# A fused state-space mixer and squared-ReLU feed-forward block on one core: transposes from f32, decay logs in one product, the square on ScalarE, and another order of a round's pieces

## The chip, the cores and the metric

The kernel runs on one core of a Trainium2 chip. Its engines are TensorE (PE in the profile, with its weight loads as PEld), VectorE (DVE), ScalarE (ACT), GpSimd (POOL) and SyncE (SP), which only issues DMAs here. The metric is the device time of one launch in microseconds (us).

## The reference

The input is 16 sequences of 512 tokens with 256 features. Each goes through two blocks with a residual around each.

```python
# mixer (per sequence; 8 heads of 64, state of 128)
zxbcdt = layernorm(x) @ in_proj_w.T                 # z 512 | xBC 768 | dt 8
xBC = silu(conv1d(xBC, 4 taps, causal) + conv_b)    # x 512 | B 128 | C 128
dt = softplus(dt + dt_bias);  dA = exp(dt * A)
h = h * dA_t + x_t * dt_t * B_t                     # a scan over the tokens
y = h @ C_t + D * x
y = norm_w * y * rsqrt(mean(y*y) + eps) * silu(z)
x = x + y @ out_proj_w.T
# feed-forward
h = bitlinear(layernorm(x), w_fc) + gate * (xn @ v.T @ fast_b.T @ u.T)
r = max(h, 0)
x = x + bitlinear(r * r, w_proj)                    # 256 -> 1024 -> 256
```

## The kernel before

All of a sequence's data stays in the on-chip memory. The five engines run programs of their own, each in the order in which the code issues its instructions, and meet only through semaphores; nothing reorders them. Sequence `s` passes through the mixer in round `s`, and in the same round the feed-forward part of sequence `s - 1` is done, piece by piece between the mixer's pieces (`round_` of each engine). The first projections, the norm and the step sizes of sequence `s + 1` also stand at the end of round `s`. There are 16 rounds; round 0 has no feed-forward part but prepares weights (the hooks, `prepare`), rounds 1 to 15 are alike but for the last one's missing successor, and `finish` does the last feed-forward part.

A sequence is cut into `NC` = 4 chunks `c` of 128 tokens. The scan is done per chunk as products:

- `project(s, k)`: ten pieces of the input projection, each 6 products of 512 columns (`three`: every f32 operand is held as a high and a low half-precision part, and high·high, high·low and low·high are summed). `conv` on DVE adds three taps per channel tile, `conv_init` and `conv_silu` on ACT stand ahead of it and behind.
- `decay_logs(s, q, c, g)`: for chunk `c` and four heads `g`, a 128x512 tile of differences of the cumulated decay logs, with -30000 above the diagonal. ACT takes the exponential (`decay_matrix`), DVE multiplies by the products B·C (`weigh`, `Gm`), and `intra` multiplies by x. Rows of the sums reach TensorE by `cum_rows`, one transpose, and two copies on DVE (`dt_steps` 23 and 24, `cT` and `ncT`).
- `state`, `inter`, `from_state`, `next_state`, `decay_state`, `add_skip`: the state between chunks. `y_sum` gives a chunk's y.
- `square` (ACT), `rms` (POOL), `gated` (DVE) norm and gate y into `yg`. Then `gate_high` (ACT, `ygh`), `gate_low` (POOL, `ygl`), `gate_transpose` (PE, eight half-precision transposes), `gate_copy` (ACT, `ygT`), `out_product` (PE), `residual` (DVE).
- The second norm per chunk: `moments`, `stats2`, `norm2`, then `high2` (ACT), `low2` (POOL), `transpose2` (PE), `copy2` (ACT).
- The feed-forward part: `up(s, q, j)` for eight tiles `j` of the hidden layer, `relu` (ACT, from the PSUM bank into `r`), `relu_square` (DVE, from the bank and `r` into `r2`, and only then is the bank free), `relu_high` (ACT), the low part on POOL for six tiles (`relu_low`) and on DVE for two, and `down(s, c)`.

PSUM has eight banks, so that most pieces wait for a bank: `proj_banks` are shared by projections, `d_banks` (decay logs) and the bank of `up`, and `ps_t0`, `ps_t1` by all transposes and the output product.

Of the kernel before, what the change touches and what calls it, by code (L numbers as in the profile page):

```python
# [24 lines left out]
ALU = mybir.AluOpType  # L25
# [21 lines left out]
NLP = NJ - 2  # L47
# [3 lines left out]
FLOOR = -104.0  # L51
# [15 lines left out]
DVE_MX_WO, DVE_MXD_WO, DVE_WO, DVE_SUMS, DVE_DN, DVE_WEFF, DVE_MX_UP, DVE_MXD_UP, DVE_LOW_UP, DVE_ALL = 25, 27, 41, 34, 43, 67, 69, 71, 79, 85  # L67


def build(nc, u, in_proj_w, conv_w, conv_b, dt_bias, A_log, D, norm_w, out_proj_w,  # L70
          fast_b, w_fc, w_proj, lr_u, lr_v, gate, out):
    S = u.shape[0]
    with ExitStack() as ctx:
# [18 lines left out]
        def half(b, n):  # L92
# [52 lines left out]
        cT = sb("cT", [NR, 2, P], BF16)  # L145
        ncT = sb("ncT", [NR, 2, P], BF16)
# [18 lines left out]
        ygh = sb("ygh", [P, 2, DI], F16)  # L165
        ygl = sb("ygl", [P, 2, DI], F16)
# [1536 lines left out]
```

## Time and profile before

| | |
|---|---|
| median of three runs | 1173.97 us (1173.67 to 1175.34) |
| the profiled execution's own time | 1175.66 us |
| its span in the trace | 1173.9 us |
| busy, share of the span | PE 89%, PEld 59%, DVE 81%, ACT 61%, POOL 54% |
| the chain that ended last, by engine | DVE 53%, ACT 18%, POOL 10%, PE 9%, issue 8% |
| mean granted clock of TensorE | 0.981 |
| a round in the middle of the run | 67.6 us |

"Busy" merges the spans of an engine's instructions; a TensorE instruction's span is longer than the time until the next one can start. "Issue" is time in which nothing that the profile shows was waited for. The profiled execution took 1.7 us more than the median.

### The profile page before, as it was taken

To read this page: it belongs to the slowest core of one execution; us is meant where nothing else is said; L and a number is where in the kernel's file an instruction comes from. 1 tells how busy PE (TensorE), PEld (TensorE's weight loads), DVE (VectorE), ACT (ScalarE), POOL (GpSimd) and SP (SyncE) were. 2 spreads that over 40 slices of the span, in tenths; PEclk is the share of its full clock that TensorE was granted. 3 is DMA by queue.
4 is the path that set the end of the run, shared out by engine and by line. 5 is a ranking of instruction groups with operands and counts; after the bars stand their busy time and mean duration, and the time that the engine had idled before them with its cause. 6 is when DMAs were issued, how large, how long until landed. Compare 5 with 4: busy or idle time off the path is not lost.

```text
span 1173.9 us, 20456 instructions
## 1 busy us (share of the span) xinstructions
PE 1046.5 (89%) x7541; PEld 687.4 (59%) x7541; DVE 952.6 (81%) x1989; ACT 716.2 (61%) x1265; POOL 638.7 (54%) x894
## 2 busy tenths in 40 slices
PE   4687899999999999989999999998999999999977
PEld 3264465565656566565656656565665656565653
DVE  7878789787888978788887978797897879788742
ACT  3654665748475674847566584757657484765633
POOL 6553274654637375564737465473746646373653
PEclk9997899999999999999999999999999999999988
DMA  6000000000000000000010100000010000000000
GB/s 174 1 1 1 19 6 32 1 16 22 10 28 6 32 1 21 17 11 28 5 33 1 37 1 10 28 6 32 6 33 1 11 28 10 28 6 15 1 19 18
DMA packets 24675, 22.16 MB, mean 19 GB/s; under 512 B 5352, under 2 KB 24064, under 8 KB 24576
## 3 DMA queue, kind: packets, MB, share of 16 engines
q1 hardware_dynamic: 24576, 20.84, 5.7%
q8 instruction: 61, 1.00, 0.4%
q14 instruction: 38, 0.31, 0.1%
HBM read 12.45 MB, written 8.39 MB: 18 GB/s over the span
## 4 chain that ended last, share of the span: by engine, by line
DVE 53%; ACT 18%; POOL 10%; PE 9%; issue 8%; DMA 1%; DVEq 0%; POOLq 0%; SPq 0%
DVE acc L971 15%; PE ps_f L1327 4%; ACT r L629 4%; DVE r L1047 4%; DVE xn L1039 3%; ACT ysq L610 3%; DVE yb L1009 3%; DVE xn L889 3%; ACT rT L633 2%; DVE dtw L936 2%; DVE Mb L981 2%; POOL hd L389 2%; DVE yg L1020 2%; DVE rT L1051 2%; ACT L602 2%
## 5 line engine op out<-in xcount | busy, mean ns | idle before, releaser
L424 POOL TENSOR_TENSOR rT<-r,rT 128x512 f16<-128x512 f32 x96 | 112.1, 1169 | 135.3 <-ACT rT L633 134.4
L1327 PE MATMUL ps_f<-xn2T,w_up 128*128 128x512 f16 x474 | 116.8, 383 | 22.8 <-DVE r L1047 22.1
L1426 PEld LDWEIGHTS ps_y<-tok,Mb 128*128 128x128 f32 x1024 | 126.0, 194 | 15.5 <-issue 8.2
L1047 DVE SCALAR_TENSOR_TENSOR r<-ps_f,r 128x512 f32<-128x512 f32 x79 | 54.0, 683 | 87.7 <-ACT r L629 51.7
L1426 PE MATMUL ps_y<-tok,Mb 128*128 128x64 f32 x1024 | 122.9, 274 | 0.0
L408 POOL TENSOR_TENSOR ygl<-yg,ygh 128x512 f16<-128x512 f32 x64 | 73.9, 1154 | 88.1 <-ACT ygh L614 88.1
L1327 PE MATMUL ps_t<-w_o,ygT 128*128 128x256 f16 x768 | 96.0, 275 | 28.2 <-DVE tok L995 24.8
L618 ACT ACTIVATE x2h<-xn 128x256 f16<-128x256 f32 x64 | 26.5, 415 | 129.2 <-DVE xn L1039 129.2
L1327 PEld LDWEIGHTS ps_t<-w_o,ygT 128*128 128x128 f16 x768 | 71.9, 100 | 52.2 <-DVE tok L995 33.6
L1488 PE MATMUL ps_f<-w_dn,rT 128*128 128x256 f16 x768 | 93.3, 276 | 2.8 <-ACT rT L633 2.3
L633 ACT ACTIVATE rT<-r 128x512 f16<-128x512 f32 x128 | 80.3, 628 | 17.1 <-DVE r L1047 17.1
L1327 PEld LDWEIGHTS ps_f<-xn2T,w_up 128*128 128x128 f16 x474 | 43.9, 98 | 79.7 <-DVE r L1047 33.3
L610 ACT ACTIVATE ysq<-yb 128x512 f32<-128x512 f32 x64 | 40.1, 627 | 79.4 <-DVE yb L1009 79.4
L1488 PEld LDWEIGHTS ps_f<-w_dn,rT 128*128 128x128 f16 x768 | 75.1, 99 | 15.3 <-DVE r L1047 2.7
L1020 DVE SCALAR_TENSOR_TENSOR yg<-yb,rv,sz 128x512 f32<-128x512 f32 x64 | 61.5, 961 | 23.1 <-POOL rv L404 23.1
L597 ACT ACTIVATE ygT<-ps_t 128x1024 f16<-128x1024 f16 x64 | 64.6, 1009 | 21.1 <-PE ps_t L1448 21.1
L614 ACT ACTIVATE ygh<-yg 128x512 f16<-128x512 f32 x64 | 40.2, 628 | 60.3 <-DVE yg L1020 60.3
L396 POOL TENSOR_TENSOR ti<-ti,tok 128x512 f32<-128x512 f32 x48 | 69.0, 1437 | 12.7 <-DVE ti L1000 12.7
L420 POOL TENSOR_TENSOR x2l<-xn,x2h 128x256 f16<-128x256 f32 x64 | 42.8, 669 | 59.2 <-ACT x2h L618 59.2
L1327 PE MATMUL ps_proj<-xn2T,w_up 128*128 128x512 f16 x294 | 72.4, 383 | 0.6 <-DVE r L1047 0.6
L971 DVE SCALAR_TENSOR_TENSOR acc<-ps_d,cwu,acc 128x511 f32<-128x511 f32 (+2 forms) x96 | 70.8, 737 | 0.0
L971 DVE SCALAR_TENSOR_TENSOR acc<-ps_proj,cwu,acc 128x511 f32<-128x511 f32 (+2 forms) x96 | 70.3, 732 | 0.1
(277 smaller groups left out, 2850.5 us busy)
## 6 DMA issues: line engine op xcount, KB each, us to landing
x_sb<-in_L_attn_u SPq DMA_DIRECT2D x16, 512.0 KB, 3.9
out<-ob SPq DMA_DIRECT2D x64, 128.0 KB, 1.7
tok<-in_L_attn_in_proj_w SPq DMA_DIRECT2D x1, 1280.0 KB
rT<-in_L_ffn_w_fc SPq DMA_DIRECT2D x1, 1024.0 KB, 7.9
rT<-in_L_ffn_w_proj SPq DMA_DIRECT2D x1, 1024.0 KB, 10.1
raw_out<-in_L_attn_out_proj_w SPq DMA_DIRECT2D x1, 512.0 KB, 5.4
raw_u<-in_L_ffn_u SPq DMA_DIRECT2D x1, 64.0 KB, 9.7
tok<-in_L_attn_in_proj_w SPq DMA_DIRECT2D x1, 8.0 KB
```

Of the source, the lines that this page charges most:

```text
L396: nc.gpsimd.tensor_tensor(ti2[:, :], ti[:, :], XD[:, c % 2], ALU.add).then_inc(ti2_done, 1)
L408: nc.gpsimd.tensor_tensor(ygl[:, c % 2], yg[:, c % 2], ygh[:, c % 2], ALU.subtract).then_inc(ygl_done, 1)
L424: nc.gpsimd.tensor_tensor(rT[:, LO, j], r2[:, j % 2], rT[:, HI, j], ALU.subtract).then_inc(rl_done, 1)
L597: nc.scalar.activation(ygT[:, c % 2].rearrange("p a b t -> p (a b t)"), half(ps_t[1], 2 * DI), ACT.Copy).then_inc(yT_copied, 1)
L610: nc.scalar.activation(ysq[:, :], yb[:, c % 2], ACT.Square, accum_out=ssq[:, c:c + 1]).then_inc(ssq_done, 1)
L633: nc.scalar.activation(rT[:, HI, j], r2[:, j % 2], ACT.Copy).then_inc(rh_done, 1)
L971: V.scalar_tensor_tensor(acc[:, (k + a) % 4, d:T], proj_banks[PROJ.index(("c", m)) % NPB][:, 0:T - d], cwu[:, m, 3 - d:4 - d], acc[:, (k + ...
L1020: V.scalar_tensor_tensor(yg[:, c % 2], yb[:, c % 2], rv[:, 2, c:c + 1], sz[:, c], ALU.mult, ALU.mult).then_inc(yg_done, 1)
L1047: V.scalar_tensor_tensor(r2[:, j % 2], bank[:, :], 0.0, r[:, j % 2], ALU.max, ALU.mult).then_inc(r2_done, 1)
L1327: i = mm(ps, lhs(wp, xp, k), rhs(wp, xp, k), start=(a == 0 and k == 0), stop=(a == 2 and k == kk - 1))
L1426: i = mm(ps_y[:, h * HD:(h + 1) * HD], Mb[:, 2 * (c % 2) + h // 4, h % 4, :], Xdt[:, c % 2, h * HD:(h + 1) * HD], start=True, stop=True)
L1488: i = mm(down_banks[c][:, 0:DM], rT[:, part, j, c * P:(c + 1) * P], w_dn[:, j, :], start=(part == HI and j == 0), stop=(part == LO and j = ...
```

## The change

Five things are changed together.

1. The decay logs become one product each. Its weights (`sums_w`) hold, per chunk, 24 rows of the cumulated sums (three bf16 parts for 8 heads), 12 rows that pick the chunk, and 64 rows of ones for the mask; its moving operand (`sums_r`) holds -1 in each head's rows, the same sums laid out along the tokens in rows 24 to 35, and -30000 in the 64 rows of the mask, which works in pairs of tokens. `cum_rows` makes four small transposes, ACT copies them (`sum_rows`), and SP writes them to a DRAM tensor and reads them back in another layout (`decay_rows`). Steps 23 and 24 on DVE are gone. The one element of each pair that this mask leaves is taken out of `Gm` (`g_mask` on DVE; `Gm` was a plain copy on ACT), and `FLOOR`, the least decay log of a token, is -88.5 instead of -104, so that its exponential with the other sign stays finite.
2. `yg` and `xn2` are transposed as f32 (four and two transposes instead of eight and four); the high part is then taken from PSUM by ACT and the low part from PSUM by DVE, straight into `ygT` and `xn2T`.
3. The square of the ReLU is an ACT instruction on `r`; `up` waits for `r_done`, not for `r2_done`.
4. All eight low parts of the squares are on POOL.
5. The pieces of a round stand in another order on every engine.

```diff
+            def decay_rows(s):
+                sp.wait_ge(rows_done, at(s, 1, 0))
+                sp.dma_start(sums, sums_w[0:NR, :, :].rearrange("p c t -> p (c t)")).then_inc(rows_saved, 16)
+                sp.wait_ge(rows_saved, (s + 1) * 16)
+                if s:
+                    sp.wait_ge(d_mm, at(s - 1, 2 * NC, 2 * NC - 1))
+                for a in range(3):
+                    sp.dma_start(sums_r[NR + a * NC:NR + (a + 1) * NC, :, :],
+                                 sums[a * NH:(a + 1) * NH, :].rearrange("h (c t) -> c h t", c=NC)).then_inc(rows_loaded, 16)
...
+            decay_rows(0)
+            decay_rows(1)
...
+                        if c == NC - 1:
+                            decay_rows(s + 2)
                         store(s, c)
...
+            def sum_rows(s):
+                act.wait_ge(dt_mm2, at(s, 2, 1))
+                if s:
+                    act.wait_ge(d_mm, at(s - 1, 2 * NC, 2 * NC - 1))
+                else:
+                    act.wait_ge(prep_pool, POOL_PICK)
+                nc.scalar.activation(sums_w[0:NR, :, :].rearrange("p c t -> p (c t)"), half(ps_t[0], 2 * 512).bitcast(BF16)[0:NR, 0:NC * P],
+                                     ACT.Copy).then_inc(rows_done, 1)
...
+            def relu_square(s, j):
+                act.wait_ge(r_done, at(s, NJ, j))
+                if j >= 2:
+                    act.wait_ge(rl_done, at(s, NJ, j - 2))
+                nc.scalar.activation(r2[:, j % 2], r[:, j % 2], ACT.Square).then_inc(r2_done, 1)
...
+            def g_mask(s):
+                dve.wait_ge(g_mm, at(s, 1, 0))
+                V.tensor_tensor(Gm[:, :, :], ps_t[1][:, :].rearrange("p (c t) -> p c t", c=NC),
+                                tri[:, :].unsqueeze(1).to_broadcast([P, NC, P]), ALU.mult).then_inc(g_done, 1)
...
+            def gate_low(s, c):
+                dve.wait_ge(yTh_done, at(s, NC, c))
+                V.tensor_tensor(ygT[:, c % 2, LO].rearrange("p b t -> p (b t)"), ps_t[1][:, :],
+                                ygT[:, c % 2, HI].rearrange("p b t -> p (b t)"), ALU.subtract).then_inc(yT_copied, 1)
...
+            def low2(s, q, c):
+                dve.wait_ge(x2Th_done, at(s, NC, c))
+                V.tensor_tensor(xn2T[:, q, LO, :, c * P:(c + 1) * P],
+                                ps_t[1][:, 0:KD * P].rearrange("p (b t) -> p b t", b=KD),
+                                xn2T[:, q, HI, :, c * P:(c + 1) * P], ALU.subtract).then_inc(x2T_copied, 1)
...
-                    elif k == 23:
-                        dve.wait_ge(dt_mm2, at(s, 2, 1))
...
-                rows = pick[:, c * NH + 4 * g:c * NH + 4 * g + 4, :]
-                for h in range(4):
-                    mm(d_banks[g][:, h * P:(h + 1) * P], pick[:, c * NH + 4 * g + h, :], cT[:, q], start=(h == 0), stop=False)
-                mm(d_banks[g][:, :], identb[:, :], above[:, :, :].rearrange("p h t -> p (h t)"), start=False, stop=False)
-                mm(d_banks[g][:, :], ncT[:, q], rows.rearrange("k h p -> k (h p)"), start=False, stop=True).then_inc(d_mm, 1)
+                mm(d_banks[g][:, :], sums_w[:, c, :], sums_r[:, 4 * g:4 * g + 4, :].rearrange("k h t -> k (h t)"),
+                   start=True, stop=True).then_inc(d_mm, 1)
...
-                pe.wait_ge(ygh_done, at(s, NC, c))
-                pe.wait_ge(ygl_done, at(s, NC, c))
...
+                pe.wait_ge(yg_done, at(s, NC, c))
+                for m in range(DI // P):
+                    i = tr(ps_t[1][:, m * P:(m + 1) * P], yg[:, c % 2, m * P:(m + 1) * P], ident[:, :])
...
-                    pe.wait_ge(r2_done, at(s, NJ, j - 1 if j < 3 else j - 2))
+                    pe.wait_ge(r_done, at(s, NJ, j - 1 if j < 3 else j - 2))
```

TensorE at the start of a round, before: the transposes of the last chunk's `ygh` and `ygl`, a projection, the output product of that chunk (`ps_t<-w_o,ygT`), a projection, the transposes for the second norm.

```order
L1448 MATMUL ps_t<-ident,ygh 128x128 x4
L1448 MATMUL ps_t<-ident,ygl 128x128 x4
L1327 MATMUL ps_y<-xnT,w_in 128x512 x6
L1327 MATMUL ps_t<-w_o,ygT 128x256 x12
L1327 MATMUL ps_i<-xnT,w_in 128x512 x6
L1462 MATMUL ps_t<-ident,x2h 128x128 x2
L1462 MATMUL ps_t<-ident,x2l 128x128 x2
```

The same place now:

```order
L1473 MATMUL ps_t<-ident,yg 128x128 x4
L1356 MATMUL ps_y<-xnT,w_in 128x512 x6
L1356 MATMUL ps_i<-xnT,w_in 128x512 x6
L1356 MATMUL ps_t<-w_o,ygT 128x256 x12
L1484 MATMUL ps_t<-ident,xn 128x128 x2
L1356 MATMUL ps_proj<-w_in,xnT 128x512 x6
```

The output product stands behind two projections instead of one, and the transposes read the f32 tiles.

VectorE at the end of a round, before: the last chunk's y (`yb`), three steps of the step sizes, its gated product (`yg`), the first taps of the next sequence's convolution (`acc`), then residual and moments of another chunk.

```order
L1009 TENSOR_TENSOR yb<-ps_y,ti 128x512
L940 SCALAR_TENSOR_TENSOR dt_<-dtw 128x32
L942 TENSOR_TENSOR dtw<-dt_,a_neg 128x32
L944 TENSOR_SCALAR dtw<-dtw 128x32
L1020 SCALAR_TENSOR_TENSOR yg<-yb,rv,sz 128x512
L971 SCALAR_TENSOR_TENSOR acc<-ps_proj,cwu,acc 128x511
L971 SCALAR_TENSOR_TENSOR acc<-ps_d,cwu,acc 128x511
L946 COPY dtw<-ps_t 128x32
L948 TENSOR_TENSOR dtw<-ps_t,dtw 128x32
L1057 TENSOR_TENSOR ot<-ps_f,dn_bc 128x256
L950 CAST cp<-dtw 128x4x8
L1025 SCALAR_TENSOR_TENSOR x<-ps_t,u_out,x_sb 128x256
```

Now the last rows of a round and the first two of the next:

```order
L1064 BN_AGGR mv<-st 128x2
L1081 TENSOR_TENSOR ot<-ps_f,dn_bc 128x256
L1073 TENSOR_TENSOR xn2T<-ps_t,xn2T 128x2x128
L1044 SCALAR_TENSOR_TENSOR yg<-yb,rv,sz 128x512
L990 SCALAR_TENSOR_TENSOR acc<-ps_proj,cwu,acc 128x510
L990 SCALAR_TENSOR_TENSOR acc<-ps_d,cwu,acc 128x510
L990 SCALAR_TENSOR_TENSOR acc<-ps_proj,cwu,acc 128x509
L990 SCALAR_TENSOR_TENSOR acc<-ps_d,cwu,acc 128x509
L1081 TENSOR_TENSOR ot<-ps_f,dn_bc 128x256
L990 SCALAR_TENSOR_TENSOR acc<-ps_proj,cwu,acc 128x511
L1049 TENSOR_TENSOR ygT<-ps_t,ygT 128x512
```

The gated product of the last chunk stands at the very end, and the low part of its transpose (`ygT<-ps_t,ygT`) behind four taps, a scaling of the feed-forward's result (`ot`) and a fifth tap.

ScalarE in the middle of a round, before: ReLUs (`r<-ps_f`), high parts (`rT<-r`), exponentials of the decay logs (`ps_d<-ps_d`) and the copy of the next sequence's norm (`xh`).

```order
L629 ACTIVATE r<-ps_f,u_relu 128x512
L602 ACT_TABLE_LOAD
L602 ACTIVATE ps_d<-ps_d 128x512
L602 ACTIVATE ps_proj<-ps_proj 128x512
L633 ACTIVATE rT<-r 128x512
L629 ACTIVATE r<-ps_proj,u_relu 128x512
L629 ACTIVATE r<-ps_f,u_relu 128x512
L633 ACTIVATE rT<-r 128x512
L552 ACTIVATE xh<-xn 128x1024
L633 ACTIVATE rT<-r 128x512
```

The same place now:

```order
L639 ACTIVATE r<-ps_f,u_relu 128x512
L645 ACTIVATE r<-r 128x512
L620 ACT_TABLE_LOAD
L620 ACTIVATE ps_d<-ps_d 128x512
L639 ACTIVATE r<-ps_f,u_relu 128x512
L649 ACTIVATE rT<-r 128x512
L565 ACTIVATE xh<-xn 128x1024
L645 ACTIVATE r<-r 128x512
L639 ACTIVATE r<-ps_proj,u_relu 128x512
L624 ACTIVATE hst<-ps_i 128x512
L649 ACTIVATE rT<-r 128x512
L645 ACTIVATE r<-r 128x512
```

Each hidden tile has three instructions on ScalarE (`r<-ps_f`, `r<-r`, `rT<-r`), and the copy of the first chunk's state (`hst<-ps_i`), for which the product `inter` of chunk 1 waits, stands behind four of them and `xh`.

## Rows read from the trace of the kernel before

**Rows 1.** Two rounds: length, busy PE, PEld, DVE, ACT, POOL, clock, DMA.

```profile
502.33:570.00 67.67, 62.82 (x468) 41.39 (x467) 57.13 (x120) 43.08 (x75) 37.97 (x54) 1.00 0.05 17
570.00:637.60 67.60, 62.83 (x468) 41.39 (x466) 57.07 (x120) 43.08 (x75) 37.80 (x54) 1.00 0.06 17
```

**Rows 2.** TensorE in order of time: start, length (us), the piece, count.

```profile
531.00 0.23 PE L1348 MATMUL ps_t<-identb,cp 128*96 128x128 bf16 x1
...
550.35 0.39 PE L1400 MATMUL ps_d<-cT,pick 96*128 96x128 bf16 x4
...
550.58 0.38 PE L1401 MATMUL ps_d<-above,identb 128*128 128x512 bf16 x1
...
550.80 0.38 PE L1402 MATMUL ps_d<-pick,ncT 96*128 96x512 bf16 x1
...
551.02 0.38 PE L1400 MATMUL ps_proj<-cT,pick 96*128 96x128 bf16 x4
...
551.68 0.60 PE L1415 MATMUL ps_t<-ident,xc 128*128 128x128 f32 x4
```

**Rows 3.** TensorE later in that round: `ygh` transposes and what follows `ygl`'s.

```profile
568.49 0.40 PE L1448 MATMUL ps_t<-ident,ygh 128*128 128x128 f16 x4 [0.43 <-ACT xnT L557]
...
568.94 1.08 PE L1440 MATMUL ps_i<-tok,Bt 128*128 128x512 f32 x2
```

**Rows 4.** Groups of instructions in both rounds: busy us, mean ns, idle before.

```profile
L424 POOL TENSOR_TENSOR rT<-r,rT 128x512 f16<-128x512 f32 x12 | 14.0, 1171 | 16.3 <-ACT rT L633 16.2
...
L633 ACT ACTIVATE rT<-r 128x512 f16<-128x512 f32 x16 | 10.1, 628 | 2.3 <-DVE r L1047 2.3
...
L408 POOL TENSOR_TENSOR ygl<-yg,ygh 128x512 f16<-128x512 f32 x8 | 9.2, 1154 | 11.3 <-ACT ygh L614 11.3
...
L597 ACT ACTIVATE ygT<-ps_t 128x1024 f16<-128x1024 f16 x8 | 8.1, 1009 | 2.4 <-PE ps_t L1448 2.4
...
L1051 DVE TENSOR_TENSOR rT<-r,rT 128x512 f16<-128x512 f32 x5 | 7.5, 1532 | 0.0
...
L1047 DVE SCALAR_TENSOR_TENSOR r<-ps_f,r 128x512 f32<-128x512 f32 x10 | 6.8, 682 | 10.4 <-ACT r L629 5.8 <-POOL rT L424 4.6
...
L981 DVE TENSOR_TENSOR Mb<-ps_d,Gm 128x512 f32<-128x512 f32 x8 | 5.5, 685 | 2.3 <-ACT ps_d L602 2.3
...
L614 ACT ACTIVATE ygh<-yg 128x512 f16<-128x512 f32 x8 | 5.0, 628 | 7.2 <-DVE yg L1020 7.2
...
L622 ACT ACTIVATE xn2T<-ps_t 128x512 f16<-128x512 f16 x8 | 4.7, 588 | 1.3 <-PE ps_t L1462 1.3
...
L618 ACT ACTIVATE x2h<-xn 128x256 f16<-128x256 f32 x8 | 3.3, 415 | 16.5 <-DVE xn L1039 16.5
...
L1057 DVE TENSOR_TENSOR ot<-ps_f,dn_bc 128x256 f32<-128x256 f32 x6 | 2.5, 414 | 0.0
...
L593 ACT ACTIVATE Gm<-ps_t 128x512 f32<-128x512 f32 x2 | 1.2, 597 | 0.3 <-PE ps_t L1387 0.3
```

**Rows 5.** Waits of TensorE in both rounds: us in total, times, longest.

```profile
PE ps_f L1327 <- DVE r L1047: 2.9, 4, 1.3
...
PE ps_t L1343 <- ACT ygT L597: 2.6, 2, 1.4
...
PE ps_t L1327 <- DVE tok L995: 2.5, 4, 1.1
...
PE ps_t L1448 <- ACT xnT L557: 0.9, 2, 0.4
```

**Rows 6.** VectorE in order of time: two taps of the convolution.

```profile
539.69 0.74 DVE L971 SCALAR_TENSOR_TENSOR acc<-ps_i,cwu,acc 128x511 f32<-128x511 f32 x1
...
540.35 0.74 DVE L971 SCALAR_TENSOR_TENSOR acc<-ps_d,cwu,acc 128x511 f32<-128x511 f32 x1
```

**Rows 7.** DMA issues over the run: count, size, median us to landing.

```profile
out<-ob SPq DMA_DIRECT2D x64, 128.0 KB, 1.7
...
raw_u<-in_L_ffn_u SPq DMA_DIRECT2D x1, 64.0 KB, 9.7
```

More of the change, by code:

```diff
@@ L481, in _ @@
             input_stats(0)
-            pick_rows(0)
+            for a in range(3):
+                head_rows(a)
             input_low(0)
-            pick_rows(1)
             pool.wait_ge(prep_dve, DVE_P2_IN)
@@ new lines, in round_ @@
+                gate_high(s, 1)
+                if nxt:
+                    dt_exp_abs(s + 1)
+                square(s, 2)
+                high2(s, q, 0)
+                if nxt:
+                    conv_init(s + 1, 0)
+                hook(2)
+                hook(3)
+                gate_high(s, 2)
+                square(s, 3)
+                if nxt:
+                    conv_init(s + 1, 1)
+                    decays(s + 1, p)
+                hook(4)
+                high2(s, q, 1)
+                if nxt:
+                    conv_init(s + 1, 2)
+                    sum_rows(s + 1)
@@ new lines, in round_ @@
+                next_state(s, 1)
+                gated(s, 0)
+                y_sum(s, 1)
+                weigh(s, 2, 0)
+                skip(s, q, 2)
+                gate_low(s, 0)
+                weigh(s, 2, 1)
+                gated(s, 1)
+                hook(2)
+                residual(s, q, 0)
+                if ffn:
+                    down_scale(s - 1, 0)
+                moments(s, q, 0)
+                moments_sum(s, q, 0)
+                weigh(s, 3, 1)
+                if nxt:
+                    dt_steps(s + 1, p, 0, 2)
@@ new lines, in round_ @@
+                hook(3)
+                gated(s, 2)
+                if nxt:
+                    dt_steps(s + 1, p, 7, 8)
+                low2(s, q, 0)
+                if nxt:
+                    dt_steps(s + 1, p, 8, 10)
+                from_state(s, q, 3)
+                if nxt:
+                    dt_steps(s + 1, p, 10, 11)
+                residual(s, q, 1)
+                if ffn:
+                    down_scale(s - 1, 1)
+                gate_low(s, 2)
+                moments(s, q, 1)
@@ new lines, in round_ @@
+                if ffn:
+                    up(s - 1, p, 7)
+                state(s, 1)
+                if nxt:
+                    pe.wait_ge(xhT_copied, at(s + 1, 1, 0))
+                    input_transpose(s + 1, LO)
+                hook(1)
+                intra(s, 1)
+                inter(s, 2)
+                if nxt:
+                    pe.wait_ge(xlT_copied, at(s + 1, 1, 0))
+                if not nxt:
+                    pe.wait_ge(g_done, at(s, 1, 0))
+                gate_transpose(s, 0)
```

634 lines of the change are left out of this document (282 added, 352 removed).

## The prediction, made before the changed kernel ran

> **What bounds the kernel now.** I read the busy times by stretch first, in the middle of the run, where one round is like the next. A round lasts 67.6 us, and TensorE is busy for 62.8 of it, VectorE for 57.1, ScalarE for 43.1 and GpSimd for 38 [rows 1]. The chain of waits runs mostly over VectorE, but that chain counts what was late at each hand-off; in length it is TensorE that has 4.8 us left and VectorE that has 10.5. So a round is TensorE's work plus about 4.8 us in which it waits. The granted clock is 1.00 in both rounds, and I take it to stay there.
>
> Next I read whom TensorE waits for [rows 5], in two rounds together: 2.9 us for the square of the ReLU on VectorE before it may reuse a bank of `up`; 2.6 for ScalarE's `ygT` ahead of the cumulating product; 2.5 for VectorE's `tok` ahead of the output product; 0.9 for ScalarE's `xnT` ahead of a gate transpose. That is 8.9 of the 9.6 us. Per round: 1.45, 1.3, 1.25 and 0.45.
>
> **TensorE's work.** A decay-log piece takes 0.67 us from its start to the next one's (550.35 to 551.02), of which each 512-column product holds the engine 0.22 (550.58, 550.80, 551.02) and the four narrow ones 0.23 [rows 2]. After the change there is one 512-column product, 0.22. Eight pieces a round: 8 x 0.45 = 3.6 us less. `cum_rows` goes from one narrow transpose to four; one of its kind costs about 0.06 (0.23 for four, above), so 0.2 more. The gate's transposes were eight in half precision, 0.45 us from 568.49 to the next piece at 568.94 [rows 3]; now they are four in f32. Four f32 transposes show a span of 0.60 (551.68), which outlasts its hold on the engine by about as much as a 512-column product's 0.38 outlasts 0.22, so 0.44 [rows 2]: no difference, nor for the second norm's two against four. Sum: 3.4 us less, 59.4 us of TensorE's work a round.
>
> **The other engines.** VectorE loses eight squares of 0.68, two low parts of 1.53 [rows 4] and two copies of 96x128, each between nothing and the 0.41 of a 256-column piece, so 0.2: 8.9 us. It gains four `gate_low`, one `g_mask` and four `low2`. The trace shows none of the three. What is nearest is a product of one PSUM and one SBUF operand over 512 columns, 0.685, and over 256, 0.414. The far end is the low part that it now makes from two SBUF tiles, 1.53 [rows 4]. I take the near ones, because the new pieces read PSUM as those do: 5 x 0.68 + 4 x 0.41 = 5.1 us. VectorE then has 57.1 - 8.9 + 5.1 = 53.3 us.
>
> ScalarE loses four copies of 1.01, four of 0.63, four of 0.42, four of 0.59 and the copy of `Gm`, 0.60: 11.2 us. It gains eight squares (0.63, by the SBUF-to-SBUF copies), four high parts from PSUM (0.60), four of half that width (0.42) and `sum_rows` (0.60): 9.7 us. It ends at 41.6 us [rows 4]. The order shows one table load at the first SiLU and one at the first exponential of a round, as before, so no load is added. GpSimd gives up four low parts of 1.15 and four of half the width and takes two more of 1.17 [rows 4]; it has less to do than before. All three stay below TensorE's 59.4 us.
>
> **TensorE's waits.** The 1.45 us for the square goes: the bank is now free after the ReLU, whose successor, the square, hides beside the next products. The 0.45 goes with the shorter gate chain: `yg` went through ScalarE (0.63) and GpSimd (1.15) before its transposes and through ScalarE (1.01) behind them; now only ScalarE (0.60) and VectorE (0.68) follow [rows 4], 1.5 us less for each chunk. The 1.3 for the cumulating product stays: its bank comes free earlier, but the step sizes that it reads now stand behind more pieces on VectorE (three moments, a residual and the low part of chunk 2). The 1.25 for the output product stays, as that piece still waits for `tok`.
>
> Two waits are new. At the start of a round the output product of the last chunk waits for `gate_low`, and on VectorE there are, from the moment `yg` is done, four taps of the convolution at 0.66 (539.69 to 540.35 [rows 6]), a scaling of 0.41, a fifth tap and the low part itself, 0.68: 4.4 us. TensorE has the transposes, 0.44, and two projections of six products, 2 x 1.3, to fill them: 3.0. It waits about 1.3 us; and behind the output product stand the transposes of the second norm and three projections. In the middle of a round `inter` of chunk 1 waits for ScalarE's state copy, which stands behind the 512-wide pieces of three hidden tiles and `xh`; I put 0.3 on this, between nothing (TensorE has an `up`, a state product and a decay piece ahead of it) and the 0.9 that I get when I add ScalarE's pieces one behind the other.
>
> So the idle time is 4.8 - 1.45 - 0.45 + 1.3 + 0.3 = 4.5 us, and a round 59.4 + 4.5 = 63.9 us, 3.7 less than now.
>
> **The transfer through DRAM.** It is new, twice a round in a row: a write, a wait on SP for its landing, then three reads. Its stores' nearest row lands in 1.7 us, the slowest small load in 9.7 [rows 7]: 3.4 to 19.4 us for the trip. TensorE does not need the rows before the first decay log, and from `cum_rows` to that is 19.35 us now (531.00 to 550.35 [rows 2]), about 17 with the shorter pieces. I take a value near the low end, since the slow rows are from the start, when many loads are under way at once, and cost it at nothing. What is queued behind SP's wait is the last store of a sequence and the load of the sequence after next; both have several us. If the cover were gone, each us beyond 17 would be one us a round.
> The Trainium skill, "DMA: Bandwidth & Descriptors" (Anatomy of one DMA), puts the fixed cost of one DMA at about 2 us, most of it the receipt from the target's memory. By it the trip would be about 4 us, an estimate from that page, and the sum would stay as it is, while by the trace's slowest load a round would lose 2.4 us. The store's 1.7 us agrees with the page; no row of before shows a write followed by a read of the same place.
>
> **The sum.** Rounds 1 to 15 have both parts: 15 x 3.7 = 55.5 us. Round 0 waits for the preparation of weights rather than for TensorE, so I give it nothing. In `finish` the last gate chain is 1.5 us shorter and the last second norm by about as much, while a hidden tile needs three pieces of ScalarE (0.63 or more each) where there were two; together 2 us less. 1175.7 of the profiled execution less 57.5 is 1118. The median of the runs is 1.7 below that execution, so 1116.
>
> **The rivals.**
> The waits move (chance 0.17). VectorE and TensorE alternate all through the second half of a round, and VectorE's free time stays what it was only if every hand-off in the new order fits. If the two new waits come at their full size (1.3 and 0.9) and each of the four chunks' `gate_low` holds the output product by 0.3 us more, the idle time is 6.3, a round 65.7, and the run about 1144. For it: the long row of VectorE pieces above. Against it: the chain per chunk is shorter by 1.5 us.
>
> The waits vanish too (0.14). If VectorE's 53.3 us and the earlier banks leave only 2 us of waiting, a round is 61.4 us and the run 1175.7 - 15 x 6.2 - 2 - 1.7 = 1079. For it: ScalarE and GpSimd leave the gate's chain, and no bank waits for a square. Against it: the 1.25 and 1.3 of [rows 5] have reasons that the change leaves.
>
> VectorE's new pieces are slow (0.07); this one ends on the other side. If the subtraction from PSUM of a half-precision SBUF tile runs like the low part of now, 1.53, the nine new pieces cost 5 x 0.85 + 4 x 0.6 = 6.7 us more than I took, VectorE has 60 us of work in a row of hand-offs in which it idled 10.5, and a round comes to about 69 us: 1175.7 + 15 x 1.4 - 3.7 = 1193. It decides at 3.7 us a round, or 0.4 for each piece. Against it: `L981` and `L1047` also read PSUM and SBUF, beside a busy GpSimd, and took 0.68.
>
> The transfer is late (0.04): at 19.4 us a round is 66.3, the run 1152; a loss only beyond 20.7 us.
>
> **How the numbers follow.** My forecast has 0.56, with a range of its own from 1100 to 1132; 0.02 is left for what I don't see. Below 1088 lies most of the rival in which waits vanish, above 1150 the two last and some of the first. That leaves out about 0.2, so the range is 1088 to 1150. A measurement tells 0.2% from no change; faster by more than that 0.88, within it 0.03, slower 0.09.
>
> **What would show it.** In the trace after: a round of about 64 us, with TensorE busy 59.4; the decay product once per piece, 0.22 to the next; no wait of `up` on VectorE; a wait of `ps_t<-w_o,ygT` for `ygT`'s low part of about 1.3 us once a round; `gate_low` and `g_mask` at 0.68, `low2` at 0.41; landings of the new DMAs of 2 to 4 us, and nobody waiting for them. A busy time of TensorE far from 59.4 would break the first step; VectorE's new pieces over 1.1 us, or a clock below 1.00 in the middle, the whole.

## The result and the profile after

The changed kernel takes 1043.62 us (median of 4, 1043.25 to 1044.72), the kernel before on the same chip 1173.82 (1173.57 to 1175.34): a ratio of 0.889, 95% interval 0.888 to 0.891. The prediction was 1116 (1088 to 1150), so the sign was right and the size less than half: 130 us where 58 were forecast. The profiled execution took 1043.98 us.

Two rounds from the middle, the view of [rows 1] (columns: the stretch, its length, then busy us and count for PE, PEld, DVE, ACT, POOL, then the granted clock):

```profile
467.87:527.10 59.23, 58.82 (x405) 39.33 (x406) 48.18 (x117) 41.12 (x75) 32.04 (x49) 1.00 0.06 20
527.10:586.35 59.25, 58.84 (x406) 39.38 (x407) 48.19 (x117) 41.13 (x75) 32.07 (x49) 1.00 0.06 20
```

A round is 8.4 us shorter; 15 of them are 126 of the 130 us. TensorE is busy for 58.8 us, 4.0 less, and idle for 0.4, where it was 4.8. VectorE fell from 57.1 to 48.2. None of the four waits of TensorE in [rows 5] is left; this is the whole list of its waits for both rounds:

```profile
PE ps_i L1460 <- ACT hst L624: 0.4, 2, 0.2
```

The new and the changed pieces on VectorE and ScalarE (lines grouped by form; behind the bar busy us and mean ns of one):

```profile
L1049 DVE TENSOR_TENSOR ygT<-ps_t,ygT 128x512 f16<-128x512 f32 x8 | 5.5, 687 | 2.7 <-ACT ygT L615 2.7
L1073 DVE TENSOR_TENSOR xn2T<-ps_t,xn2T 128x256 f16<-128x256 f32 x8 | 3.4, 422 | 0.5
L996 DVE TENSOR_TENSOR Gm<-ps_t,tri 128x512 f32<-128x512 f32 x2 | 1.4, 680 | 0.0
L1068 DVE TENSOR_SCALAR xn<-x,mv,rv 128x256 f32<-128x256 f32 x8 | 3.2, 404 | 0.0
L959 DVE SCALAR_TENSOR_TENSOR dtw<-dtw 128x32 f32<-128x32 f32 x10 | 1.8, 184 | 0.1
L645 ACT ACTIVATE r<-r 128x512 f32<-128x512 f32 x16 | 10.0, 642 | 0.1
```

`gate_low` and `g_mask` (0.69 and 0.68 us) and `low2` (0.42) cost what the prediction took, within 0.01 us. But `norm2` (`L1068`) and a step of the step sizes (`L959`) are shorter with nothing changed in them: 404 and 184 ns, where they took 550 and 484.

The start of a round in time order (start, length). TensorE transposes `yg` of the last chunk, does two projections and then the output product, and VectorE's low part (`L1049`) ends at 536.62, before the output product starts at 537.25. SP writes the rows at 534.89, and their reads follow at 536.31:

```profile
531.67 0.74 DVE L1044 SCALAR_TENSOR_TENSOR yg<-yb,rv,sz 128x512 f32<-128x512 f32 x1
...
534.17 0.66 PE L1473 MATMUL ps_t<-ident,yg 128*128 128x128 f32 x4
534.66 1.46 PE L1356 MATMUL ps_y<-xnT,w_in 128*128 128x512 f16 x6
534.89 0.33 SPq L276 DMA_DIRECT2D sums<-sums_w  x1
535.94 0.68 DVE L1049 TENSOR_TENSOR ygT<-ps_t,ygT 128x512 f16<-128x512 f32 x1
535.96 1.46 PE L1356 MATMUL ps_i<-xnT,w_in 128*128 128x512 f16 x6
536.31 0.96 SPq L281 DMA_DIRECT2D sums_r<-sums  x3
537.25 0.38 PE L1356 MATMUL ps_t<-w_o,ygT 128*128 128x256 f16 x2
```

### The profile page after: what moved, and what is told of

The parts are those of the page before. It is cut to its first block, busy times and chain, and to the rows that moved or that the text cites. A ratio compares the mean times of both kernels' runs of the same rounds, so it can differ in the third digit from the quotient of the medians.

```text
span 1042.3 us, 18414 instructions
## 1 busy us (share of the span) xinstructions
PE 981.0 (94%) x6565; PEld 652.4 (63%) x6565; DVE 811.3 (78%) x1941; ACT 684.9 (66%) x1265; POOL 543.3 (52%) x802
## 4 chain that ended last, share of the span: by engine, by line
PE 55%; ACT 34%; DVE 5%; issue 4%; SPq 1%; POOL 1%; DMA 0%; POOLq 0%; DVEq 0%; ACTq 0%
PE ps_t L1356 9%; PE ps_proj L1356 8%; PE ps_f L1508 8%; ACT r L645 6%; PE ps_y L1454 6%; ACT r L639 5%; ACT rT L649 5%; PE ps_d L1356 4%; PE ps_t L1473 3%; ACT xc L593 3%; ACT xnT L570 3%; PE ps_proj L1508 3%; ACT sz L597 2%; PE ps_y L1356 2%; PE ps_i L1356 2%
## 5 line engine op out<-in xcount | busy, mean ns | idle before, releaser
L431 POOL TENSOR_TENSOR rT<-r,rT 128x512 f16<-128x512 f32 x128 | 147.7, 1160 | 159.4 <-ACT rT L649 158.8
L1454 PE MATMUL ps_y<-tok,Mb 128*128 128x64 f32 x1024 | 126.7, 278 | 0.0
L628 ACT ACTIVATE ysq<-yb 128x512 f32<-128x512 f32 x64 | 41.1, 642 | 100.4 <-DVE yb L1033 100.4
L1005 DVE TENSOR_TENSOR Mb<-ps_proj,Gm 128x512 f32<-128x512 f32 x64 | 43.8, 685 | 79.1 <-ACT ps_proj L620 79.1
L411 POOL TENSOR_TENSOR ti<-ti,tok 128x512 f32<-128x512 f32 x48 | 62.5, 1302 | 49.3 <-DVE ti L1024 49.3
L423 POOL TENSOR_TENSOR rv<-mv,epsb 128x1 f32<-128x1 f32 x64 | 12.1, 190 | 135.8 <-DVE mv L1064 135.8
L437 POOL TENSOR_TENSOR ob<-ot,x 128x256 f32<-128x256 f32 x64 | 46.3, 734 | 66.7 <-DVE ot L1081 59.5
L645 ACT ACTIVATE r<-r 128x512 f32<-128x512 f32 x128 | 79.9, 640 | 0.5
L1014 DVE TENSOR_TENSOR tok<-ps_t,dt_ 128x512 f32<-128x512 f32 x64 | 43.9, 687 | 38.7 <-PE ps_t L1443 38.7
L593 ACT ACTIVATE xc<-acc 128x512 f32<-128x512 f32 x96 | 60.6, 631 | 3.7 <-DVE acc L990 3.5
L620 ACT ACTIVATE ps_proj<-ps_proj 128x512 f32<-128x512 f32 x64 | 38.9, 608 | 36.2 <-PE ps_proj L1429 36.1
```

Source lines behind the costliest of these rows:

```text
L411: nc.gpsimd.tensor_tensor(ti2[:, :], ti[:, :], XD[:, c % 2], ALU.add).then_inc(ti2_done, 1)
L431: nc.gpsimd.tensor_tensor(rT[:, LO, j], r2[:, j % 2], rT[:, HI, j], ALU.subtract).then_inc(rl_done, 1)
L437: nc.gpsimd.tensor_tensor(ob[:, c % 2], ot[:, c % 2], x2[:, q, c], ALU.add).then_inc(ob_done, 1)
L593: nc.scalar.activation(xc[:, CONV_ORDER[k]], acc[:, k % 4], ACT.Silu).then_inc(xc_done, 1)
L645: nc.scalar.activation(r2[:, j % 2], r[:, j % 2], ACT.Square).then_inc(r2_done, 1)
L1014: V.tensor_tensor(Xdt[:, c % 2].rearrange("p (h d) -> p h d", h=NH), xt, dt_[:, q, c].unsqueeze(2).to_broadcast([P, NH, HD]), ALU.mult).th ...
```

## The experiments

Times are medians of 4 runs, ratios to the kernel before on the same chip. Theory 1: the order removed the waits. Theory 2: the pieces did. Theory 3: VectorE, and GpSimd beside it, set the pace. Theory 4: order and pieces pay only together. A round and TensorE's busy time in it ("PE busy") are in us and come from the middle of each profiled run; where two values stand, they are of two rounds in a row.

| kernel | us | ratio (95%) | a round | PE busy |
|---|---|---|---|---|
| a_pieces: all new pieces, old order | 1211.7 | 1.030 to 1.033 | 69.7 | 61.6 |
| b_decay: before + part 1 | 1168.0 | 0.993 to 0.996 | 67.3 | 59.7 |
| b_f32: before + part 2 | 1234.7 | 1.049 to 1.052 | 72.6 | 64.3 |
| b_square: before + parts 3, 4 | 1205.5 | 1.025 to 1.028 | 68.8 | 63.0 |
| o_order: old pieces, new order | 1433.2 | 1.219 to 1.222 | 85.5 | 70.3 |
| o_order2: the same, `g_copy` later | 1376.4 | 1.171 to 1.175 | 80.2, 81.3 | 68.2 |
| n_old_decay: after - part 1 | 1156.7 | 0.983 to 0.987 | 66.7 | 63.5 |
| n_old_decay2: the same, `g_copy` later | 1082.8 | 0.921 to 0.925 | 61.9 | 61.7 |
| n_old_transposes: after - part 2 | 1309.0 | 1.113 to 1.116 | 76.0 | 64.2 |
| n_old_square: after - parts 3, 4 | 1121.5 | 0.953 to 0.956 | 64.8 | 58.8 |
| a_act_moves | 1260.5 | 1.072 to 1.077 | 73.0, 73.8 | 62.1, 63.1 |
| a_act_moves2 | 1249.4 | 1.063 to 1.066 | 73.3, 72.3 | 62.6, 61.8 |
| n_out_early | 1055.4 | 0.898 to 0.900 | 59.9 | 58.9 |
| n_up_square | 1054.4 | 0.897 to 0.899 | 59.9 | 58.6 |
| n_pool_extra | 1065.0 | 0.906 to 0.909 | 60.6 | 58.9 |
| n_trips4 | 1132.4 | 0.963 to 0.966 | 64.8, 65.1 | 60.1 |

### Pieces in the old order

In `a_pieces` each new piece takes the place of the old one that it replaces; `gate_low` stands on VectorE behind the weighing of the chunk after next. The other three take one part each, in the same way. Where a new piece stands in the old order, or an old one in the new, was my choice in all these runs; another placing can give another time.

> All of the changed pieces (decay log as one product, f32 transposes, square on ScalarE, all low parts of the squares on GpSimd), but in the order of the kernel before. Theory 1, the order took the waits away: TensorE has 59 us of work a round but keeps about 4.5 us of waits, a round is 63 to 65 us, the run 1105 to 1135 us (ratio 0.94 to 0.965). Theory 2, the pieces themselves took the waits away (shorter gate chain, banks free earlier, less work on VectorE) and the order adds little: a round under 60.5 us, the run 1043 to 1065 us (ratio under 0.91).

> The kernel before with part 1 alone (decay logs as one product, rows through DRAM, g_mask on VectorE). TensorE loses 3.4 us of work a round. Both theories: if TensorE's work is what sets a round, 15 x 3.4 = 51 us less, 1123 us (ratio 0.956). Theory 3, VectorE's row of hand-offs sets the second half of a round (57 us of work with stretched instructions): TensorE only waits longer, under 15 us less, ratio above 0.987.

> The kernel before with part 2 alone (transposes of yg and xn2 as f32, high part by ScalarE and low part by VectorE from PSUM). VectorE gains 4 x 0.69 + 4 x 0.42 = 4.4 us a round, ScalarE loses 4 us, GpSimd loses 6.7 us. Theory 1: only the 0.45 us wait goes, 5 to 10 us less (ratio 0.99 to 0.996). Theory 2: the shorter chain frees more than the one wait, 20 us or more less (ratio under 0.983). Theory 3: VectorE is nearer to full and the run is no faster or slower, ratio 0.995 to 1.03, unless its own instructions get shorter as GpSimd has less to do.

> The kernel before with parts 3 and 4 alone (square of the ReLU on ScalarE, all eight low parts on GpSimd). VectorE loses 8 x 0.68 + 2 x 1.53 = 8.5 us a round, ScalarE gains 5.1, GpSimd 2.3. Theory 1: the 1.45 us wait for the square goes, 22 us less (ratio 0.981). Theory 3: VectorE's 8.5 us free the other hand-offs too, 40 us or more less (ratio under 0.966). If all parts add up and the order does nothing, the three ratios of the single parts multiply to the changed kernel's 0.889.

Theory 2 falls: all new pieces in the old order are 38 us slower than the kernel before. Theory 1's 1105 to 1135 is missed as well. `b_decay` came out as theory 3 had it: it removes 3.1 us of TensorE's work a round and wins 0.4 us of time, since waits grow, among them the gate transpose's for `xnT` (from 0.4 to 1.3 us), and one for `xh` is new (1.0). `b_f32` missed all ranges given for it, at 1.051 where the slowest was 1.03; so did `b_square`, for which both theories named a gain. TensorE's longest waits in two rounds of `a_pieces` (us in total, times, longest), and two stretches of the first:

```profile
PE ps_t L1323 <- DVE tok L1000: 6.1, 4, 2.3
PE ps_t L1440 <- ACT xnT L560: 2.9, 2, 1.4
PE ps_t L1323 <- DVE ygT L1030: 2.1, 2, 1.0
```

```profile
570.00:580.00 10.00, 7.74 (x47) 4.56 (x45) 4.69 (x6) 9.84 (x18) 8.53 (x10) 1.00 0.00 1
580.00:590.00 10.00, 9.35 (x56) 6.89 (x57) 7.19 (x15) 2.72 (x6) 6.52 (x11) 0.83 0.01 2
```

ScalarE is 98% busy in the first stretch and 27% in the next: three pieces per hidden tile are crowded into one part of the round, and TensorE idles for 2.3 us there. In the next stretch the granted clock is 0.83. The largest waits of the round are another matter, two of the output product for `tok` on VectorE, 2.3 us together. In all a round has 8.1 us of idle time and 2.8 us more of busy time for the same instructions (61.6 against 58.8). The crowd alone does not make the waits. In the changed kernel ScalarE has a stretch that is just as full, and TensorE idles for 0.2 us in it:

```profile
497.00:507.00 10.00, 9.81 (x62) 6.36 (x61) 5.18 (x9) 10.00 (x20) 9.80 (x12) 1.00 0.01 2
```

What differs is which piece stands where in the crowd. In `b_square` a wait of 2.6 us a round for `ygl` is new: GpSimd's two further low parts stand ahead of `gate_low` in my placing.

### Old pieces in the new order

> Part 5 alone: the pieces of the kernel before (decay logs in six products, half-precision transposes with the copies on ScalarE and low parts on GpSimd, squares on VectorE) in the changed kernel's order; a piece that the changed kernel doesn't have stands right ahead of the piece that waits for it, a square right behind its relu's place. Theory 1, the order took the waits away by itself: TensorE's 62.8 us of work and at most 2 us of waits, a round of 63 to 65 us, 1100 to 1135 us (ratio 0.94 to 0.965). Theory 4, order and pieces only fit together: the waits of the kernel before stay or grow as they did when the new pieces stood in the old order, ratio 0.985 or more.

> The changed kernel with part 1 taken back (decay logs in six products, rows by two copies on VectorE, Gm copied by ScalarE). Theory 1: with no waits to hide in, TensorE's 3.4 us more a round are all time: 15 x 3.4 = 51, and no more than 0.5 us of new waits a round, 1090 to 1103 us (ratio to before 0.928 to 0.94). Theory 4: the waits come back too, over 1110 us (ratio over 0.945). For comparison: in the old order the same part gave only 6 us.

> The changed kernel with parts 3 and 4 taken back (square of the ReLU on VectorE from the bank, two low parts on VectorE). TensorE has the same work, ScalarE 5 us less, VectorE 8.5 us more, 56 to 57 of 59. Theory 1: waits for squares up to 0.5 us a round, under 1055 us (ratio under 0.90). Theory 4: VectorE is too full for the order, and the 1.45 us wait for the square and more come back: 1065 us or more (ratio 0.907 or more).

> The changed kernel with part 2 taken back (gate and second norm split into half-precision parts by ScalarE and GpSimd ahead of their transposes, copied by ScalarE behind them). TensorE has the same work, the gate's chain is 1.5 us longer for each chunk, GpSimd has 6.7 us more beside VectorE's short instructions. Theory 1: at most 1 us of waits a round, under 1060 us (ratio under 0.903). Theory 4: the longer chain holds the output product or the cumulating product in each chunk, 2 us a round or more, 1075 us or more (ratio 0.916 or more).

All four came out in theory 4's ranges. Where each fails (waits of TensorE; `n_old_transposes`, `n_old_square` and `n_old_decay`, two rounds each):

```profile
PE ps_t L1500 <- POOL ygl L436: 17.7, 8, 3.1
...
PE ps_t L1514 <- POOL x2l L441: 5.1, 6, 1.3
```

```profile
PE ps_f L1375 <- DVE r L1065: 6.9, 4, 2.0
PE ps_y L1473 <- DVE Mb L988: 2.3, 2, 1.2
```

```profile
PE ps_t L1428 <- ACT xc L575: 5.7, 2, 2.8
```

The new order puts `gate_transpose` so close behind `gated` that the old detour over ScalarE and GpSimd makes it wait about 3 us three times a round. The last list looks different: a single wait, and ScalarE shows its cause. `g_copy` stood right behind `b_copy`, as in the kernel before, but `g_product` now comes later, so ScalarE waits 2.9 us for it, with the SiLUs that TensorE needs queued behind:

```profile
600.43 0.59 ACT L584 ACTIVATE Bt<-ps_t 128x512 f32<-128x512 f32 x1
603.94 0.60 ACT L588 ACTIVATE Gm<-ps_t 128x512 f32<-128x512 f32 x1 [2.93 <-PE ps_t L1398]
```

So I moved that one copy:

```diff
                 b_copy(s)
-                g_copy(s)
...
                     relu_square(s - 1, 1)
+                g_copy(s)
                 decay_matrix(s, 0, 0)
```

> The changed kernel with part 1 taken back, as in the run n_old_decay, but with ScalarE's copy of Gm eight pieces later (right ahead of the first exponential). In n_old_decay TensorE's only wait in a round was 2.85 us for ScalarE's SiLU of the convolution, which stood behind that copy, and the granted clock was 0.80 in the stretch after it. Theory 1 (the order fits these pieces too, the copy was misplaced): the wait and the dip of the clock go, a round is 59.2 + 3.4 = 62.6 us or a little more, 1090 to 1108 us. Theory 4 (the order doesn't fit the old pieces): other waits of 2 us or more take its place, over 1125 us.

> The kernel of o_order (old pieces in the new order) with ScalarE's copy of Gm eight pieces later, the move that took n_old_decay from 1157 to 1083 us. In o_order this copy led to 2.3 us of wait a round for the SiLU of the convolution and a clock of 0.84 in the stretch after; the waits for GpSimd's low parts are 12 us a round and stay. So 2.3 to 4.5 us a round less, 1365 to 1400 us. Theory 1 (only the copy was misplaced, the order fits the old pieces): under 1175 us.

`n_old_decay2` took 1082.8 us, 7 below the lower end of theory 1's range (1090 to 1108) and far from theory 4's: one copy moved is 74 us. I had the copy's price too low, and that of part 1 too high. TensorE has no wait left in it (61.69 busy of 61.92), so this is the price of part 1 by itself where nothing hides it: 2.7 us a round, 39 us. For `o_order2` the expectation of 1365 to 1400 was met too: the copy gave 57 us, and the 9 us a round of waits for `ygl` stay. So the order fits the old decay logs, and does not fit the old transposes.

### Three moves on ScalarE in the old order

```diff
+                if nxt:
+                    input_high(s + 1)
                 if ffn:
                     relu_square(s - 1, 3)
                     relu_high(s - 1, 3)
-                if nxt:
-                    input_high(s + 1)
```

`input_copy(HI)` and `input_copy(LO)` likewise move ahead of the square and high part of tiles 5 and 7.

> All new pieces in the order before, as in a_pieces, with three moves on ScalarE alone: the high part of the next input norm one tile earlier, and its two copies from PSUM each ahead of a square and a high part of the feed-forward. In a_pieces TensorE waited for these three 0.32, 0.85 and 1.43 us a round while ScalarE was 98% busy for 20 us, and the granted clock was 0.83 in the 10 us behind. If these waits are what they seem: 2 us a round and, where the dip goes with them, 2.8 more: 1140 to 1182 us. If ScalarE's crowd only delays something else: less than 10 us below a_pieces, over 1200 us.

The second case came: the run is over 1200 us, and not even below `a_pieces`. The three waits that I aimed at shrank from 2.6 to 0.9 us, and yet the run is 49 us slower. Two others grew: one for the state copy is new (1.0), and that of the first output product for `tok`, 0.6 and 2.3 us in two rounds of `a_pieces`, is 4.1:

```profile
525.04 0.63 ACT L639 ACTIVATE rT<-r 128x512 f16<-128x512 f32 x1
525.75 1.16 POOL L431 TENSOR_TENSOR rT<-r,rT 128x512 f16<-128x512 f32 x1 [1.12 <-ACT rT L639]
526.87 0.19 POOL L415 TENSOR_TENSOR rv<-ssq,epsd 128x1 f32<-128x1 f32 x1
...
537.86 2.53 PE L1323 MATMUL ps_t<-w_o,ygT 128*128 128x256 f16 x11 [4.13 <-DVE tok L1000]
```

The high part of tile 5 is 2.1 us later in the round, GpSimd's low part waits for it, and `rms` of chunk 0 stands behind that low part on GpSimd. I moved that low part behind `rms`:

> The kernel of a_act_moves with one more move, on GpSimd: the low part of hidden tile 5 behind the first chunk's rms, not ahead of it. In a_act_moves ScalarE made the high part of tile 5 2.1 us later in the round, GpSimd's low part stood ahead of rms and waited for it, and everything from the gate of chunk 0 on was 2.1 us later (39.4 to 41.5 us into the round). If that row is the cause: the gate chain is 2 to 4 us earlier, the wait of 4.1 us for the output product falls below 1.5, the dip of the clock to 0.81 shrinks, and the run is below 1200 us, maybe as low as 1140. If not: within 10 us of 1260.

`rms` and `yg` are 2.3 us earlier, but the run won 11 us only, which is nearer to the second case (within 10) than to the first, and the wait is still 3.9. A row of the same kind stands ahead of it: the low part of tile 7 (its high part stands behind the other copy that I moved) is ahead of `add_skip` on GpSimd, whose result `y_sum` of chunk 1 needs:

```profile
527.91 1.16 POOL L431 TENSOR_TENSOR rT<-r,rT 128x512 f16<-128x512 f32 x1 [0.34 <-ACT rT L639]
...
529.03 1.26 POOL L411 TENSOR_TENSOR ti<-ti,tok 128x512 f32<-128x512 f32 x1
530.40 0.69 DVE L1014 TENSOR_TENSOR yb<-ps_y,ti 128x512 f32<-128x512 f32 x1 [1.35 <-POOL ti L411]
```

That this second row is the rest was read from the trace and not tried.

### Single steps of the prediction in the new kernel

`n_out_early` moves the output product, `n_up_square` changes one wait, `n_pool_extra` adds three GpSimd products, `n_trips4` repeats the DRAM trip:

```diff
                 project(s, 3)
-                project(s, 4)
                 if ffn:
                     out_product(s - 1, 3)
+                project(s, 4)
...
-                    pe.wait_ge(r_done, at(s, NJ, j - 1 if j < 3 else j - 2))
+                    pe.wait_ge(r2_done, at(s, NJ, j - 1 if j < 3 else j - 2))
...
                 rms(s, 2)
+                extra(0, 2)
                 add_skip(s, 3)
+                extra(2, 3)
```

> The changed kernel with one move on TensorE: the last chunk's output product stands between the first and the second projection of a round, as in the kernel before, not behind the second. The prediction had this product wait 1.3 us even behind both. By the rows of after, VectorE's low part of that chunk ends 3.9 us after the start of the gate transposes, and the transposes and one projection take 1.9: a wait of 1.5 to 2.2 us a round, and 15 of them, 1058 to 1078 us. If there is slack behind it that takes it up (the transposes of the second norm wait less), under 1050 us.

> The changed kernel, but up waits for the square (r2_done), as in the kernel before, and not for the ReLU. The square is on ScalarE either way. The prediction gave this bank wait 1.45 us a round, 22 us in all. By the rows of after the square stands one to three pieces of ScalarE behind its ReLU, 0.6 to 2 us, where ScalarE is full: theory 1, a wait of 0.5 to 2 us a round, 1050 to 1078 us. If the order has slack at these places: within 0.3%, 1041 to 1047 us.

> The changed kernel with three more GpSimd products of 128x512 a round (of an own tile, the result unused) in gaps of 2.3 and 1.9 us in which GpSimd has nothing to do. Theory 3, a VectorE instruction with all operands in SBUF waits while such a GpSimd instruction runs: the steps at these places stretch from 0.19 to up to 1.0 us, VectorE is 1.5 to 4 us busier a round, and TensorE, which has no idle time, waits 0.3 to 2 us: 1048 to 1075 us. If the two engines don't hold each other up: VectorE as busy as before and the time within 0.3%, 1041 to 1047 us.

> The changed kernel with the trip through DRAM made four times in a row for each sequence (same data). In the profile of after the write is issued at 534.9, its landing is known by 536.3, the reads are issued by 537.0, and the first decay log starts at 549.9. With 2 us for the reads' landing, one trip is about 4 us and ends 11 us before it is needed; four take 16 to 18 us and end 1 to 3 us too late: 15 to 45 us more, 1058 to 1090 us. If four are hidden too (a trip under 3.7 us): 1041 to 1050 us. If a trip takes 6 us or more: over 1150 us.

`n_out_early`: the output product waits 0.65 us a round, and the run is 11.7 us slower. That is less than the 1.5 us and the 1058 expected, for which I had misread the rows of after: the low part ends 2.5 us after the start of the transposes (534.17 to 536.62), not 3.9. `n_up_square`: 1.0 us of waits a round for the square, in two places, and 10.8 us in all, as theory 1 had it. `n_pool_extra` (columns as in the first fence):

```profile
477.49:538.09 60.60, 58.94 (x404) 39.18 (x405) 50.25 (x117) 41.16 (x75) 35.02 (x52) 1.00 0.06 20
```

```profile
530.50 2.04 POOL L443 TENSOR_TENSOR dum<-dum 128x512 f32<-128x512 f32 x2
530.53 1.06 DVE L965 TENSOR_TENSOR dtw<-dtw 128x32 f32<-128x32 f32 x1
531.51 1.57 DVE L1054 SCALAR_TENSOR_TENSOR yg<-yb,rv,sz 128x512 f32<-128x512 f32 x1
```

VectorE has the same instructions and is busy 2.1 us longer: a step of 32 columns takes 1.06 us (0.19 without), until the first GpSimd product is done, and `yg` then 1.57 (0.75). TensorE, which does nothing with GpSimd's extra work, waits 1.3 us more a round, for two results of VectorE that are now late, the low part of the second norm and the step sizes:

```profile
533.56 0.66 PE L1483 MATMUL ps_t<-ident,yg 128*128 128x128 f32 x4 [0.69 <-DVE xn2T L1083]
...
538.09 0.38 PE L1382 MATMUL ps_t<-dtw,tri 128*128 128x32 f32 x2 [0.62 <-DVE dtw L977]
```

The run is 21 us slower, inside theory 3's range.

`n_trips4`: 89 us slower, more than the 45 expected at most. The trips themselves were sized well, 3.65 us from one write to the next (SP's queue):

```profile
512.22 0.33 SPq L278 DMA_DIRECT2D sums<-sums_w  x1
513.63 0.96 SPq L283 DMA_DIRECT2D sums_r<-sums  x3
515.88 0.30 SPq L278 DMA_DIRECT2D sums<-sums_w  x1
...
525.97 0.43 SPq L269 DMA_DIRECT2D x_sb<-in_L_attn_u  x1
```

But the first to be late are not the rows. It is the load of the sequence after next, queued behind SP's waits:

```profile
DVE st L908 <- DMA x_sb<-in_L_attn_u: 12.4, 2, 6.4
```

VectorE waits 6.2 us a round for it with `x_tokens` and `g_mask` behind, and TensorE 4.4.

## Why the prediction was wrong, step by step

**TensorE's waits: this step failed.** It kept 4.5 us a round and 0.4 were left. The 4.1 us are 62 of the 72 us missed.
- The 1.3 us for the output product of the last chunk were miscounted, not only missed. The row of VectorE's pieces "from the moment `yg` is done" was right: `yg` ends at 532.4 and the low part at 536.6, 4.2 us later (4.4 forecast). But TensorE's cover was counted from the transposes, and between `yg` and these stand 1.8 us of other work. With that, 4.8 us cover 4.2, and nothing waits. `n_out_early` confirms it: with one projection (1.3 us) less it waits 0.65.
- The 1.25 for `tok` was kept because "that piece still waits". That names the semaphore and says nothing about when it is posted in the new order. It went: `tok` (`L1019`) ends at 518.4, and the output product behind it starts at 519.39.
- The 1.3 for the cumulating product was kept for another reason, the step sizes behind more pieces of VectorE. The product does stand right behind them now, but does not wait:

```profile
526.68 0.18 DVE L967 TENSOR_SCALAR dtw<-dtw 128x32 f32<-128x32 f32 x1
...
527.01 0.38 PE L1372 MATMUL ps_t<-dtw,tri 128*128 128x32 f32 x2
```

  0.15 us lie between the two. This is where VectorE's shorter steps count: in `n_pool_extra`, where a few of them are stretched again, this product waits 0.6 us.
- The 0.45 for `xnT` went as forecast, but not for the reason given, the shorter gate chain. It is a wait for ScalarE to clear the bank, not for `yg`. `b_f32` has the shorter chain in the old order and keeps it, 0.43 us a round; in the changed kernel, with the new order, it is gone. That term came out right by luck.
- The 1.45 for the square went as forecast, but the bank's early release is worth 1.0 us a round here (`n_up_square`). The wait for the state copy was forecast at 0.3 and is 0.2.

**TensorE's work**: 59.4 forecast, 58.8 measured. Part 1 gives 2.9 (61.7 in `n_old_decay2` against 58.8), not 3.4. The other 1.1 us to [rows 1] are open. The gate's transposes hold TensorE for 0.49 us (534.17 to 534.66) where the eight took 0.45, so they are no part of it; nothing was run to find the rest.

**VectorE**: 53.3 forecast, 48.2 measured. The new pieces were sized right. The 5.1 us are old pieces that got shorter: `L1068` and `L959` above, and the like. That they ran beside long GpSimd pieces before fits the rows of `L932` in the last section, and `n_pool_extra` makes steps long again in this way; it was not counted for each piece. In `a_pieces` VectorE had 51.2, so 3.0 of the 5.1 belong to the order. The prediction took each piece at the mean of a trace in which this contention was included. The rival in which the new pieces are slow had nothing for it.

**ScalarE**: 41.6 forecast, 41.1 measured. The mean was right. It says nothing of single stretches, which are 98% full in `a_pieces` and 100% in the changed kernel.

**The transfer** was costed at nothing, which held: no wait for `rows_loaded`. A trip's 3.65 us (`n_trips4`) lie at the low end of 3.4 to 19.4, and from a write to its reads it took 1.4 us (534.89 to 536.31). The Trainium skill, "DMA: Bandwidth & Descriptors" (Anatomy of one DMA), gives its 2 us of fixed cost for DMAs that GpSimd issues, and here SP issues them. The estimate of about 4 us for a trip that the prediction made from it is near the trace's 3.65. But the cover was wrongly named. Not the 17 us to the decay log decide but the load behind it on SP: three more trips (11 us) made it late by 6.

**The rivals.** "The waits vanish too" (0.14, 1079 us) was the right mechanism, and it still left 2 us of waits. What it had against it was that two waits "have reasons that the change leaves"; the chance should have been larger. The forecast named the order (part 5) only as a source of new waits. By the runs, in the placings tried, it decides the sign: the new pieces in the old order are 3% slower than before, the old pieces in the new order 17% (with the copy placed), both together 11% faster. What the new order cannot do without are the f32 transposes (11% slower with the old ones); with the old decay logs (0.923) or the old squares (0.955) it still gains, so theory 4's "only together" holds for part 2 alone. Theory 3 named the range in which `b_decay` and `n_pool_extra` came out, but not that of `b_f32`. A sum over single parts does not show it: the three ratios of the single parts multiply to 1.073, not to 0.889.

## What to carry to other kernels

Where all engines run their rows in order, a piece's price is not its duration but what it does to the hand-offs of its row: find for each wait when its semaphore is posted in the new order, from one common start on both engines, rather than keep or drop it with its cause. A shorter piece in an unsuited order can cost more than it saves, so change order and pieces together, and when a kernel falls far behind, look for one single instruction that waits with others queued behind it (one copy was 74 us here). What stands behind a waiting DMA in its queue may be the first to be late.

## What the runs showed of the hardware

**VectorE beside GpSimd.** In the kernel before, `L932`, 32 columns from SBUF to SBUF, starts inside a GpSimd product and ends with it; alone it takes 0.19 us:

```profile
517.87 1.00 DVE L932 TENSOR_TENSOR dtw<-dtw 128x32 f32<-128x32 f32 x1
```

```profile
517.66 1.16 POOL L408 TENSOR_TENSOR ygl<-yg,ygh 128x512 f16<-128x512 f32 x1 [2.25 <-ACT ygh L614]
```

`n_pool_extra` produces the same at will. The Trainium skill, "GPSIMD Engine Reference" (Specifications), names a contention on shared SBUF interfaces with VectorE instructions "in a 2-port perf mode or with two SBUF inputs"; the trace agrees for two inputs (`L932`, `L965`), and it adds the size: in these rows the short instruction ends with the GpSimd product that runs beside it. A cast of one SBUF operand does the same in the kernel before: `L954`, whose twin `L977` takes 0.17 us in the changed kernel, starts at 529.65 and takes 0.98, beside a GpSimd product from 529.44 to 530.60.

**The granted clock and the order.** TensorE's busy time for the same instructions was 58.8 us a round in the changed kernel and in `n_old_square` (6.0 us of idle time a round there, no wait over 2.0 us, the clock 1.00), but 60.1 in `n_trips4` (one wait of over 4 us) and 61.6 in `a_pieces`. In `n_old_decay` there is one wait of 2.85 us. It begins in the first stretch below, in which TensorE is busy 5.93 of 8.34 us, and ends 0.4 us into the second. That one has 0.80, a mean between the levels of 1.2 and 2.4 GHz:

```profile
597.97:606.31 8.34, 5.93 (x33) 3.24 (x31) 4.57 (x14) 5.40 (x11) 0.14 (x1) 1.00 0.00 0
606.31:614.64 8.33, 7.83 (x33) 3.80 (x35) 4.66 (x8) 8.07 (x13) 6.22 (x7) 0.80 0.01 2
```

The round is 4.8 us longer than without that wait (66.7 against 61.9): 2.85 are the wait, and 1.8 are TensorE's own busy time (63.5 against 61.7). In the kernel before, 4.8 us of waits a round of at most 1.4 us each left the clock at 1.00 [rows 1, 5].
